# Start of a fused transformer layer: x loaded in halves, rotation work of the first two head pairs redistributed

## The edit

- x arrives by two DMAs, one for each half of the tokens, and the moments of the first half start at its arrival. The DMAs of the cos and sin tables go from the SyncE queue to the ScalarE queue, behind x. The first weights are issued first, the second pair's before the tables of the feed-forward. Of the 12 matmuls at the start 9 are left, and the Fourier product goes ahead of the transposes.
- The key's cosine product of pair 0 is written to a PSUM bank. ScalarE converts the key first, then the query in two parts (128 tokens, 384 tokens), and the remainders follow the same parts.
- In pair 1 the sine products go from VectorE to GpSimd; ScalarE copies the partners from PSUM to SBUF for it.
- The weight remainder of pair 2 is made in one instruction instead of three; that of pair 1 goes behind the rotation of the first key. The three sign/abs tables of the feed-forward are made in step 6 instead of before step 0.
- TensorE scores pair 0 before it projects pair 1, with 6 idle matmuls ahead of the score.

```diff
@@ -209,17 +211,15 @@
     def sp_loads(self, sp):
         d, wa, wf, wb = self.d, self.wa, self.wf, self.wb
+        sp.dma_start(self.w_raw[:, 0, :], d["w_a"][:, 0, :]).then_inc(self.w_first_in, 16)
         sp.dma_start(self.ident[:], d["ident"]).then_inc(self.ident_in, 16)
-        sp.dma_start(self.w_raw[:, 0, :], d["w_a"][:, 0, :]).then_inc(self.w_first_in, 16)
-        for to, name in ((self.fourier, "fourier"), (self.w_four, "w_four")):
+        for to, name in ((self.w_four, "w_four"), (self.fourier, "fourier")):
             sp.dma_start(to[:], d[name]).then_inc(self.four_in, 16)
-        sp.dma_start(wa["cos"][:], d["cos"]).then_inc(self.cos_in, 16)
-        sp.dma_start(wa["sin"][:], d["sin"]).then_inc(self.sin_in, 16)
         sp.dma_start(self.w_raw[:, 1, :], d["w_a"][:, 1, :]).then_inc(self.w_second_in, 16)
+        sp.dma_start(self.w_raw[:, 2:4, :], d["w_a"][:, 2:4, :]).then_inc(self.w_third_in, 16)
+        sp.dma_start(self.w_raw[:, 4:A_PAIRS, :], d["w_a"][:, 4:A_PAIRS, :]).then_inc(self.w_rest_in, 16)
         sp.dma_start(self.w1t_raw[:], d["w1t"]).then_inc(self.w2t_in, 16)
         sp.dma_start(self.w2t_raw[:], d["w2t"]).then_inc(self.w2t_in, 16)
-        sp.dma_start(self.w_raw[:, 2:4, :], d["w_a"][:, 2:4, :]).then_inc(self.w_third_in, 16)
-        sp.dma_start(self.w_raw[:, 4:A_PAIRS, :], d["w_a"][:, 4:A_PAIRS, :]).then_inc(self.w_rest_in, 16)
         sp.dma_start(self.b_out[:], d["b_out_a"]).then_inc(self.out_bias_in, 16)
@@ -231,7 +231,11 @@
     def act_loads(self, act):
-        act.dma_start(self.x_all[:], self.d["x"]).then_inc(self.x_in, 16)
+        for n, (first, count) in enumerate(HALVES):
+            tiles = slice(first, first + count)
+            act.dma_start(self.x_all[:, tiles, :], self.d["x"][:, tiles, :]).then_inc(self.x_in[n], 16)
+        act.dma_start(self.wa["cos"][:], self.d["cos"]).then_inc(self.cos_in, 16)
+        act.dma_start(self.wa["sin"][:], self.d["sin"]).then_inc(self.sin_in, 16)
         act.wait_ge(self.half_set, 1)
@@ -439,7 +435,8 @@
...
     early_partners = {(0, Q): banks[:, 0, :], (0, K): banks[:, 1, :], (1, Q): banks[:, 4, :], (1, K): banks[:, 6, :]}
-    four_bank = banks[:, 2, :]
+    four_bank, first_key_cos = banks[:, 2, :], banks[:, 3, :]
+    first_queries, other_queries = slice(0, P), slice(P, SEQ)
     prep = Prepare(nc, ctx, raw, d, x_all, ident, minus_half, wa, wf, wb,
@@ -524,7 +524,10 @@
     def rotate(eng, which, g):
         sin_of = sin_part[:, g.par(), which, :]
-        eng.wait_ge(partners_in[which], MOVES * (g.number - EARLY + 1))
+        if g.first(EARLY):
+            eng.wait_ge(partner_copied[which], g.number)
+        else:
+            eng.wait_ge(partners_in[which], MOVES * (g.number - EARLY + 1))
         at_least(eng, rotated[which], g.number)
@@ -532,8 +535,9 @@
     def add_rotation(eng, which, g):
         n, par = g.number, g.par()
-        cos_of, sin_of = cos_part[:, par, which, :], sin_part[:, par, which, :]
-        added = four_bank if n == 0 and which == 1 else four[:]
+        to, sin_of = cos_part[:, par, which, :], sin_part[:, par, which, :]
+        first_key = n == 0 and which == 1
+        cos_of, added = (first_key_cos, four_bank) if first_key else (to, four[:])
         if n == 0:
@@ -541,7 +545,7 @@
...
         eng.wait_ge(cos_taken[which], n + 1)
-        eng.tensor_tensor(cos_of, cos_of, sin_of, ALU.add).then_inc(rotated[which], 1)
+        eng.tensor_tensor(to, cos_of, sin_of, ALU.add).then_inc(rotated[which], 1)
     def rotated_lo(eng, g, which):
@@ -552,14 +556,16 @@
...
+    def first_query_lo(eng, tokens, hi_ready, split):
+        eng.wait_ge(hi_ready, 1)
+        eng.tensor_tensor(rot_lo[:, 0, 0, tokens], cos_part[:, 0, 0, tokens], rot_hi[:, 0, 0, tokens],
+                          ALU.subtract).then_inc(split, 1)
     def pe_program(pe):
-        def wait_for_weights(g, kind):
-            if g.at(2):
-                pe.wait_ge(prep.third_split, kind + 1)
-            else:
-                pe.wait_ge(prep.w_split, g.number + 1 if g.first(2) else g.number)
+        def wait_for_weights(g):
+            pe.wait_ge(prep.w_split, g.number + 1)
         def first_query():
@@ -674,8 +684,11 @@
         def score(g, u):
             par = g.par()
+            if g.first() and u < 2:
+                pe.wait_ge((first_hi_ready, rot_hi_ready[0])[u], 1)
+            elif u == 0:
+                pe.wait_ge(rot_hi_ready[0], g.number + 1)
             if u == 0:
-                pe.wait_ge(rot_hi_ready[0], g.number + 1)
                 pe.wait_ge(rot_hi_ready[1], g.number + 1)
@@ -788,7 +801,17 @@
         def first_step():
             g, nxt, later = at(0), at(1), at(2)
+            pe.wait_ge(consts_set, 2)
+            score(g, 0)
+            project(nxt, Q, proj_ready["q"])
+            pe.wait_ge(cos_taken[1], 1)
+            project_partners(nxt, Q, partner_ready[0])
+            score(g, 1)
             unscored(g, 0)
+            pe.wait_ge(cos_taken[0], 1)
+            project(nxt, K, proj_ready["k"])
+            pe.wait_ge(v_split, 1)
+            project_partners(nxt, K, partner_ready[1])
             score(g, 2)
@@ -837,26 +860,18 @@
...
         pe.wait_ge(prep.rows_set, 1)
-        keep_clock_up(pe, banks[:, 3, 0:P], wf["mean_of_rows"][:], wf["mean_of_rows"][:], 12)
+        keep_clock_up(pe, banks[:, 3, 0:P], wf["mean_of_rows"][:], wf["mean_of_rows"][:], 9)
+        prep.pe_four(pe)
         pe.wait_ge(prep.ident_in, 16)
...
         prep.norm.pe_turn(pe, 1)
-        prep.pe_four(pe)
         first_query()
...
         project_v(at(0))
-        project(at(1), Q, proj_ready["q"])
-        pe.wait_ge(cos_taken[1], 1)
-        project_partners(at(1), Q, partner_ready[0])
-        pe.wait_ge(consts_set, 2)
-        score(at(0), 0)
-        pe.wait_ge(cos_taken[0], 1)
-        project(at(1), K, proj_ready["k"])
-        pe.wait_ge(v_split, 1)
-        project_partners(at(1), K, partner_ready[1])
-        score(at(0), 1)
+        pe.wait_ge(sin_steps[1], 1)
+        fill(banks[:, 0, :], 6)
         first_step()
@@ -877,6 +892,17 @@
...
             act.activation(pt_hi[:, u, :, :, :], turned[:, u % 2, :, :, :], ACT.Copy).then_inc(pt_hi_ready, 1)
+        def copy_partner(g, which):
+            act.wait_ge(partner_ready[which], g.number + 1)
+            act.activation(sin_part[:, g.par(), which, :], early_partners[(g.number, (Q, K)[which])],
+                           ACT.Copy).then_inc(partner_copied[which], 1)
+        def first_query_hi(tokens, ready):
+            act.wait_ge(rotated[0], 1)
+            act.activation(rot_hi[:, 0, 0, tokens], cos_part[:, 0, 0, tokens], ACT.Copy).then_inc(ready, 1)
         def copy_full(g, which, slot):
@@ -931,10 +957,13 @@
         def first_step():
             g, nxt, later = at(0), at(1), at(2)
+            copy_partner(nxt, 0)
+            prep.act_weights(act, 3)
             exps(g, 0)
             probs_hi(g, 0)
+            copy_partner(nxt, 1)
+            exps(g, 1)
             rotated_hi(nxt, 0)
-            exps(g, 1)
             copy_full(later, 0, "q")
@@ -966,6 +995,7 @@
...
                 prep.act_biases(act)
+                prep.act_signs(act)
             if g.at(7):
@@ -991,11 +1021,10 @@
...
         first_value_hi()
-        rotated_hi(at(0), 0)
         rotated_hi(at(0), 1)
+        first_query_hi(first_queries, first_hi_ready)
+        first_query_hi(other_queries, rot_hi_ready[0])
         prep.act_weights(act, 2)
-        prep.act_weights(act, 3)
-        prep.act_signs(act)
         first_step()
@@ -1057,10 +1086,11 @@
...
         add_rotation(pool, 0, at(0))
+        rotated_lo(pool, at(0), 1)
+        first_query_lo(pool, first_queries, first_hi_ready, first_split)
+        first_query_lo(pool, other_queries, rot_hi_ready[0], rot_split[0])
         for which in range(2):
-            rotated_lo(pool, at(0), which)
-        for which in range(2):
-            add_rotation(pool, which, at(1))
+            rotate(pool, which, at(1))
         run(pool, step)
@@ -1078,8 +1108,8 @@
...
                 dve.wait_ge(rot_split[which], n - 1)
-            dve.tensor_tensor(cos_part[:, g.par(), which, :], projected(g, (Q, K)[which]), cos[:],
-                              ALU.mult).then_inc(cos_taken[which], 1)
+            to = first_key_cos if n == 0 and which == 1 else cos_part[:, g.par(), which, :]
+            dve.tensor_tensor(to, projected(g, (Q, K)[which]), cos[:], ALU.mult).then_inc(cos_taken[which], 1)
         def times_both(g, which, slot):
@@ -1134,13 +1164,15 @@
         def first_step():
             g, nxt, later = at(0), at(1), at(2)
+            maxima(g, 0)
+            times_cos(nxt, 0, "q")
+            maxima(g, 1)
+            times_cos(nxt, 1, "k")
             maxima(g, 2)
-            times_sin(nxt, 1)
+            prep.dve_weights(dve, 2)
+            probs_lo(g, 0)
             times_cos(later, 0, "q")
-            prep.dve_third_weights(dve, K)
-            probs_lo(g, 0)
             maxima(g, 3)
```

(52 more changed lines are left out.)

## The computation

```python
x = x + attn_a(layernorm(x))      # the block touched
x = x + ffn(layernorm(x))         # binarised weights, gelu
x = x + attn_b(layernorm(x))      # chunked attention
x = x + ffn(layernorm(x))
def attn_a(x):                    # 16 heads of 64, n = 512
    q, k, v = heads(x @ w_qkv.T)
    fenc = fourier @ w_fproj.T + b_fproj
    q = q * cos + rotate_half(q) * sin + fenc
    k = k * cos + rotate_half(k) * sin + fenc
    out = softmax(q @ k.T / 8) @ v
    return merge(out) @ w_out.T + b_out
```

## The kernel as it stood

| What | Value |
| --- | --- |
| time, median of 3 runs (lowest, highest) | 183.47 us (182.44, 194.4) |
| profiled execution, span of its slowest core | 185.4 us (cores 177.6 to 185.4) |
| busy in that core | PE 164.4, DVE 150.8, ACT 130.8, POOL 97.2 us |
| chain that ended last, by engine | PE 38%, DVE 31%, issue 13%, ACT 12%, POOL 3%, DMA 2% |
| the maxima (L1112) and the remainders of probabilities (L1120), DVE | 38.9 us each, x32, 1.2 us for one |
| sine product (L529), additions (L541, L544), remainder (L552), POOL | 1.32, 1.28, 1.29, 1.16 us for one |
| exp (L870) and f16 copy (L879), ACT | 1.02 and 1.03 us for one |
| granted PE clock | 1.00, but 0.83 from 22 to 32 us and 0.74 from 130 to 155 us |

### One profiled run, no edit

One profiled execution on the slowest core, in us unless ns is written; L12 is line 12 of the kernel. 1 busy time (PEld: TensorE's weight loads), 2 busy tenths in 40 slices (PEclk: granted clock), 3 DMA queues, 4 the chain that ended last, 5 costly groups with the idle time before them and its releaser, 6 DMA issues.

```text
span 185.4 us, 6402 instructions; the slowest of 8 cores (177.6 to 185.4 us)
## 1 busy us (share of the span) xinstructions
PE 164.4 (89%) x2637; PEld 117.6 (63%) x2637; DVE 150.8 (81%) x277; ACT 130.8 (71%) x210; POOL 97.2 (52%) x102
## 2 busy tenths in 40 slices
PE   7896659899898897989999999899987999997774
PEld 7533327586575674766877787787745556664564
DVE  3889999899999999999999999565599556587432
ACT  3327875899997997999999958745674344454483
POOL 0356597889999889889999270014210301003320
PEclk9999988999999999999999999999998555899999
DMA  4999022031230220220300000000000000000001
GB/s 108 257 309 273 11 57 61 13 76 34 47 75 0 60 60 0 60 62 14 88 19 4 5 0 4 4 0 0 4 0 4 0 0 5 0 4 0 4 0 57
DMA packets 6308, 8.24 MB, mean 44 GB/s; under 512 B 1734, under 2 KB 3559, under 8 KB 6280
## 3 DMA queue, kind: packets, MB, share of 16 engines
q1 hardware_dynamic: 6136, 7.57, 15.9%
q10 hardware_dynamic: 144, 0.26, 0.4%
HBM read 4.42 MB, written 0.26 MB: 25 GB/s over the span
## 4 chain that ended last, share of the span: by engine, by line
PE 38%; DVE 31%; issue 13%; ACT 12%; POOL 3%; DMA 2%; DVEq 0%; ACTq 0%; POOLq 0%
DVE ah_neg_max L1112 11%; DVE ah_pt_lo L1120 8%; ACT m_banks L870 4%; PE m_banks L1279 4%; PE m_banks L1549 3%; PE m_banks L1574 3%; PE m_banks L1560 3%; PE m_banks L670 3%; ACT ah_pt_hi L879 2%; DVE ah_cos_part L1081 2%; DMA m_x_all<-in_x 2%; PE m_banks L653 2%; PE m_banks L712 1%; PE m_banks L756 1%; PE m_banks L73 1%
## 5 line engine op out<-in xcount | busy, mean ns | idle before, releaser
L1120 DVE TENSOR_TENSOR ah_pt_lo<-m_banks,ah_pt_hi 128x1024 f16<-128x1024 f32 x32 | 38.9, 1217 | 2.2 <-ACT ah_pt_hi L879 2.2
L1112 DVE TENSOR_REDUCE ah_neg_max<-m_banks 128x2 bf16<-128x1024 f32 x32 | 38.9, 1214 | 0.2
L870 ACT ACTIVATE m_banks<-m_banks 128x1024 f32<-128x1024 f32 x32 | 32.6, 1020 | 7.0 <-PE m_banks L653 7.0
L879 ACT ACTIVATE ah_pt_hi<-m_banks 128x1024 f16<-128x1024 f32 x32 | 32.8, 1025 | 0.9
L712 PE MATMUL m_banks<-ah_v_hi,ah_pt_hi 128*128 128x65 f16 x256 | 27.2, 196 | 0.6 <-DVE ah_heads_out L1129 0.2
L712 PEld LDWEIGHTS m_banks<-ah_v_hi,ah_pt_hi 128*128 128x128 f16 x256 | 23.4, 98 | 5.7 <-issue 3.9
L713 PE MATMUL m_banks<-ah_v_lo,ah_pt_hi 128*128 128x64 f16 x256 | 27.0, 194 | 0.0
L714 PE MATMUL m_banks<-ah_v_hi,ah_pt_lo 128*128 128x65 f16 x256 | 26.9, 195 | 0.0
L714 PEld LDWEIGHTS m_banks<-ah_v_hi,ah_pt_lo 128*128 128x128 f16 x256 | 23.8, 98 | 0.0
L713 PEld LDWEIGHTS m_banks<-ah_v_lo,ah_pt_hi 128*128 128x128 f16 x256 | 23.7, 99 | 0.1
L541 POOL TENSOR_TENSOR ah_sin_part<-aw_four,ah_sin_part 128x512 f32<-128x512 f32 x15 | 19.2, 1280 | 8.1 <-DVE ah_sin_part L1095 7.1
(11 more groups left out here) (234 smaller groups left out, 416.9 us busy)
## 6 DMA issues: line engine op xcount, KB each, us to landing
ah_sin_part<-ah_qk_full SPq DMA_DIRECT2D x48, 64.0 KB, 2.1
p_w_raw<-in_w_a SPq DMA_DIRECT2D x1, 768.0 KB, 10.1
aw_wo<-in_wo_a SPq DMA_DIRECT2D x1, 512.0 KB, 9.2
p_w_raw<-in_w_a SPq DMA_DIRECT2D x2, 192.0 KB, 5.8
p_w_raw<-in_w_a SPq DMA_DIRECT2D x1, 384.0 KB, 7.8
m_x_all<-in_x ACTq DMA_DIRECT2D x1, 256.0 KB, 3.5
aw_cos<-in_cos SPq DMA_DIRECT2D x1, 256.0 KB, 4.9
aw_sin<-in_sin SPq DMA_DIRECT2D x1, 256.0 KB, 6.1
```

The lines of the kernel that those rows point to most:

```text
L870: act.activation(turned[:, u % 2, :, :, :], turned[:, u % 2, :, :, :], ACT.Exp, scale=A_SCALE).then_inc(exp_ready, 1)
L879: act.activation(pt_hi[:, u, :, :, :], turned[:, u % 2, :, :, :], ACT.Copy).then_inc(pt_hi_ready, 1)
L1112: dve.tensor_reduce(neg_max[:, u, :], scores[:], AX.X, ALU.max, negate=True).then_inc(max_ready, 1)
L1120: dve.tensor_tensor(pt_lo[:, u, :, :, :], turned[:, u % 2, :, :, :], pt_hi[:, u, :, :, :], ALU.subtract).then_inc(pt_split, 1)
```

## Timing with the edit

Change in run time: +2.6%.

The kernel became slower: median 187.66 us (186.58 to 199.17, 4 runs) against 182.95 us (181.53 to 194.4, 4 runs) for the kernel before, a ratio of 1.0262 with a 95% interval of 1.0199 to 1.0325, or 4.8 us. The forecast was 181.4 us.

The account below looks back on a forecast made before the run. VectorE was taken to set the pace: its 3.6 us, partly held back by GpSimd, should end step 0 2.5 us earlier; less 0.4 for the sign tables, 2.1 us remain, giving 181.4 us, range 179.2 to 183.3.

Parts of the forecast that it names:

- together I count 0.9 us: Prologue: half of x arriving some 0.5 us sooner and the Fourier product filling a wait ahead of the transposes give 0.9 us.
- charged 0.4 us: Step 6: sign tables add 1.6 us to ScalarE's 10.89 busy in 13, of which 0.4 us counts as loss.
- The first key's sum: VectorE, first key: the sum reads PSUM and takes about 0.7 instead of 1.01 us, which gives 0.3.
- The 3.6 us taken off VectorE: VectorE's own sum: start 0.9, first key's sum 0.3, two sine products 1.2, weight remainder 1.2 us.
- whatever step 0 gains reaches the end: VectorE, almost never idle from 9.6 to 34 us, sets the pace, so step 0's earlier start or end carries through.
- price of the weight remainder: VectorE: three pieces cost 1.07, 0.97 and 0.28 us; one piece of about 0.9 saves 1.2 us.
- GpSimd's two extra products: Sine products moved to GpSimd, 1.3 us each; exp of unit 2 therefore gains about 1.5 us and not 3.6.
- let pair 1's key come 0.7 us earlier: Step 0: the rotated key ScalarE waited for at 24.94 us comes at about 24.2 us, only 0.7 earlier.
- The way to the other side: GpSimd starts steps late, every rotated key comes after ScalarE wants it; with the sign tables the kernel takes 185.5 us.

## Looking back

### Why the prediction was wrong

The forecast was 181.4 us, 2.1 us faster; the kernel became 4.8 us slower. The main cause is the start of the kernel: the first exp comes at 22.7 us instead of 18.5 (medians of the 8 cores). The second is the place of the sign tables, which make step 6 longer by 1.6 us. With the start and the tables put back and all else left changed, the kernel took as long as before (ratio 1.000, 0.995 to 1.006). So the two together are the whole loss. How it divides is shown only roughly: the attention ended 4.4 us late, and the tables put back moved its end by nothing in one kernel and by 0.8 us in another; what the start cost is the larger rest.

- **The step that failed: "together I count 0.9 us" for the start.** The prediction let the halves of x arrive 0.5 us sooner and the Fourier product fill a wait. Instead the moments began 0.8 us later (4.78 against 3.98): a half of x took longer to land than all of it had, in the two lines of core 0 below, before and after (KB of each DMA, us from issue to landing).

```profile
m_x_all<-in_x ACTq DMA_DIRECT2D x1, 256.0 KB, 3.2
m_x_all<-in_x ACTq DMA_DIRECT2D x2, 128.0 KB, 4.1
```

The Fourier product, moved to the front of TensorE's program, made a wait: it could start only at 6.9 to 8.2 us over the cores, on most of them when its table landed, while TensorE had ended its starting matmuls by 5.3, and the transposes stood behind it. I had taken it for granted that an operand in use at 7.4 us had landed long before. The profile of before gives no landing for this table, but it gave cause to ask: the identity, first on the same queue at 0.74 us, took 2.9 us to land, and the cos table, issued at 2.45 us, took 5.3 (core 0).

```profile
m_ident<-in_ident SPq DMA_DIRECT2D x1, 64.0 KB, 2.9
aw_cos<-in_cos SPq DMA_DIRECT2D x1, 256.0 KB, 5.3
```

- **The loads delayed each other.** The cos and sin tables, 512 KB, were now issued beside x and the Fourier table instead of behind them. With only the loads put back, the Fourier product began at 6.3 instead of 7.9 us and the first exp 2.7 us earlier, of which 1.6 us were left at the end of the attention; the kernel took 1.021 times the time before (1.014 to 1.028), against 1.026 (1.020 to 1.033). That run does not separate the halves of x from the tables.
- **The clock was left out.** In core 0 of the kernel before, 12 starting matmuls ended at 5.8 us and the transposes came 0.43 us later. In the changed one 9 of them end by 5.3 us, and 1.7 to 3.4 us of idleness follow over the cores. The granted clock then fell to half on all eight, and a 512-column matmul took 0.6 instead of 0.4 us. With the Fourier product behind the transposes again, but with 9 matmuls and the new loads, the transposes were early (7.0 us), the clock fell all the same on most cores, and the first cosine product came at 11.9 instead of 9.3 us. That the idleness sets off the fall is argued from this order of events, not shown: one core of the kernel before (core 1) also had the low clock (0.72 from 8 to 14 us), with 0.32 us of idleness ahead of its transposes, and its first cosine product at 10.06 us. The nearest to a price is a pair of cores with 14 starting matmuls: both began the Fourier product at 7.6 us, and the one whose clock fell had its first exp 1.3 us later. Load, order and number of matmuls have no price of their own here.
- **The sign tables: charged 0.4 us, cost 1.6 in step 6.** The prediction read 10.89 us of busy ScalarE in 13 as slack. The distance between two exps around them grew from 5.2 to 6.8 us on all cores, and went back to 5.2 when only the tables were put back. Idle time later in the step did not help: the tables stood directly ahead of an exp for which all later work waits. That is not what moving them cost the kernel: put back before step 0 in the changed kernel, they made unit 5's exp 1.2 us later, and the attention ended no sooner (124.9 against 124.8 us); with the Fourier product behind the transposes as well, they brought its end 0.8 us forward (123.8 against 124.6).
- **The first key's sum: its duration was right.** It took 0.69 us with an operand in PSUM, against 1.01 before. The first exp came 0.2 us earlier with the start as before (18.3 against 18.5).
- **The 3.6 us taken off VectorE: the work did leave (busy 145.8 instead of 149.1 us, core 0), and nothing was gained.** With the start and the tables as before, the last exp of step 0 came 1.6 us earlier (29.2 against 30.8), that of unit 5 0.4 us later. The prediction's premise that whatever step 0 gains reaches the end does not hold here. (The prediction's price of the weight remainder was low too: 1.07, 0.97 and 0.28 us against 0.9 for one piece are 1.4 us, not 1.2, and the one piece took 0.62 on core 0.) I blamed GpSimd's two extra products, but still let pair 1's key come 0.7 us earlier; with the start as before it was rotated at 26.0 instead of 24.7 us (medians), 1.3 later. Its extra products are one of two causes, and VectorE's new order is the other: pair 2's weight remainder went behind the maxima of unit 2, so TensorE waited 1.05 us for it, pair 2's query, its DMA and its rotation came late, and ScalarE waited 1.73 us for it ahead of step 1. With two operations of VectorE put back in their old order, and the sine products still on GpSimd, unit 5's exp came 1.0 us and the end of the attention 0.9 us earlier. With the sine products alone put back on VectorE, they came 0.9 and 0.8 us earlier, so neither cause is shown to be the stronger. In the changed kernel with its late start the same sine products, put back, made the stretch from the first exp to unit 5's 0.6 us longer; why is open.
- **The way to the other side that the prediction named** had two parts: rotated operands that come after ScalarE wants them, and the tables. Both came about in part: pair 1's key and pair 2's query were late, and the tables cost 1.6 us where they stood. But its 185.5 us left out the start, after which the first exp is 4.2 us late.

Left open besides: the changed kernel's lag was 3.7 us at the exp of unit 5 and 2.9 us at that of unit 24, the first of step 6; what gave 0.8 us back was not tried.

### What to carry to other kernels

An absent wait says only that the operand was there in time, not since when: before an operation is put ahead of others on an in-order engine, look for when its operand lands, above all in the first microseconds, when loads compete. Loads issued earlier on a second queue are not free either: here they went with a first product 1.57 us later. It is worth asking which loads are needed first, and what is in flight beside them. And slack in a window of 13 us is no place to put work: the question is which instruction stands directly behind it, and who waits for that one. The place that work comes from has a price too, which has to be read in the new schedule and not in the old.

### What the runs showed of the hardware

- The low clock of step 0 in the kernel before, where the granted clock was 0.83 from 22 to 32 us, was gone on all eight cores of the changed kernel (1.00), in which pair 0 is scored first. It is not the order of TensorE alone: with the start, the tables and two operations of VectorE put back, two of the eight cores (5 and 7) had 0.83 again. On core 2 pair 2's key projection took 0.61 us a matmul at 26.3 us before the change, and 0.38 us at 24.4 us with the start and the tables put back and the new order kept.
- The record of the clock can miss a drop. On core 1 of the kernel with the Fourier product alone put back it reads 1.00 from 8 to 14 us, while the first projection takes 0.61 us and the Fourier product 2.07, against 0.39 and 1.12 in the kernel before. There the durations are the safer witness.
- VectorE's sum of two operands takes 0.69 us with one of them in PSUM, and 1.01 us with both in SBUF while GpSimd worked. Its 384-column weight remainder took 0.55 us with GpSimd idle, and 1.12 and 1.42 us where it began while a GpSimd product was under way (core 2 with VectorE's old order put back, at 19.71 and 29.68 us). Where it began 0.09 us ahead of GpSimd's product it took 0.55 us, and GpSimd's 1.59 instead of 1.27 (core 2 with the start put back, at 29.49 us).
